# Inverse square roots of all norms: eleven VectorE instructions replaced by two on GpSimd

## What was changed

`rsqrt` and the addition of epsilon leave VectorE. GpSimd adds epsilon and raises to the power -0.5, in two instructions, for the local and segment norms of the first stage and the norms of the other stages. VectorE signals the variance and waits for the root. The first stage's variance also gets a shorter formula on VectorE. In the second stage GpSimd's addition `full` no longer waits for the first remainder of the same group. In the last norm, GpSimd's gathers of a group stand before the root of the group ahead of it.

```diff
+def pool_rsqrt(pool, y, v, eps, power, added, times):
+    pool.tensor_tensor(y, v, eps, ALU.add).then_inc(added, 1)
+    pool.wait_ge(added, times)
+    return pool.tensor_tensor(y, y, power, ALU.pow)
...
+        def deviation(n):
+            pool.wait_ge(var_done, n + 1)
+            pool_rsqrt(pool, row(sm, 7), row(sm, 5), eps[:, :], power[:, :], eps_added, 2 * n + 1).then_inc(dev_done, 1)
+
+        def seg_deviation(n):
+            pool.wait_ge(gvar_done, n + 1)
+            pool_rsqrt(pool, gsm[:, 1:2], gmv[:, 1:2], eps[:, 0:1], power[:, 0:1], eps_added, 2 * n + 2).then_inc(gdev_done, 1)
...
                         add_halves(n, 0)
                     elif p == 3:
                         keep_values(t, par, 1)
+                    elif p == 4:
+                        deviation(n)
                     elif p == 5:
                         gain(n, 0)
                     norm(t, p)
...
                         keep_values(n, 1 - par, 0)
+                    elif p == 7:
+                        seg_deviation(n)
...
         def variance(n, own, mark):
             own.wait(mark)
-            dve.tensor_tensor(row(sm, 0), st[:, :, 1], st[:, :, 4], ALU.add)
             dve.tensor_tensor(row(sm, 1), st[:, :, 1], st[:, :, 4], ALU.subtract)
-            m = own.done(dve.tensor_tensor(row(sm, 3), st[:, :, 2], st[:, :, 5], ALU.add))
-            own.wait(m)
-            dve.tensor_scalar(row(sm, 2), row(sm, 0), 0.5, None, ALU.mult)
-            dve.tensor_scalar(row(sm, 8), row(sm, 3), 1.0 / DH, EPS, ALU.mult, ALU.add)
-            m = own.done(dve.scalar_tensor_tensor(row(sm, 4), row(sm, 1), 0.25, row(sm, 1), ALU.mult, ALU.mult))
-            own.wait(m)
-            own.wait(own.done(dve.tensor_tensor(row(sm, 5), row(sm, 4), row(sm, 8), ALU.add)))
-            return own.done(rsqrt(own, row(sm, 5), row(sm, 7), row(sm, 6)))
+            own.wait(own.done(dve.tensor_tensor(row(sm, 3), st[:, :, 2], st[:, :, 5], ALU.add)))
+            dve.scalar_tensor_tensor(row(sm, 2), row(sm, 1), -0.5, st[:, :, 1], ALU.mult, ALU.add)
+            own.wait(own.done(dve.scalar_tensor_tensor(row(sm, 4), row(sm, 1), 0.25, row(sm, 1), ALU.mult, ALU.mult)))
+            dve.scalar_tensor_tensor(row(sm, 5), row(sm, 3), 1.0 / DH, row(sm, 4), ALU.mult, ALU.add).then_inc(var_done, 1)
...
 def layernorm(...)
-    own.wait(own.done(last))
-    own.wait(own.done(dve.tensor_scalar(ve, mv[:, :, 1], EPS, None, ALU.add)))
-    own.wait(own.done(rsqrt(own, ve, y, t)))
+    last.then_inc(var_done, 1)
+    dve.wait_ge(dev_done, times)
...
-        def group(g):
+        def group(g, last=False):
+            if not last:
+                deviation(2 * g + 2)
             for k in range(2):
                 pool.wait_ge(rot_done, 4 * g + 2 * k + 2)
-                pool.wait_ge(r1_done, 2 * g + k)
+                pool.wait_ge(r1_done, 2 * g)
                 pool.tensor_tensor(full[:, k, :], rot[:, k, 0, :], rot[:, k, 1, :], ALU.add).then_inc(full_done, 1)
-
+            if not last:
+                deviation(2 * g + 3)
```

More of the change, by code:

```diff
@@ L56, in is_first @@
     return isinstance(n, int) and n == 0
[L59 to L69, removed]
-            own.wait(own.done(last))
-    return last
+def pool_rsqrt(pool, y, v, eps, power, added, times):
+    pool.tensor_tensor(y, v, eps, ALU.add).then_inc(added, 1)
+    pool.wait_ge(added, times)
+    return pool.tensor_tensor(y, y, power, ALU.pow)
 def layer0_attention(nc, ctx, io, res):
@@ L183, in layer0_attention @@
     gv_landed = [sem(f"gv_landed{k}") for k in range(2)]
+    var_done = sem("var_done")
+    dev_done = sem("dev_done")
+    gvar_done = sem("gvar_done")
+    gdev_done = sem("gdev_done")
+    eps_added = sem("eps_added")
+    power, eps = sb("power", [P, H0]), sb("eps", [P, H0])
     dve_step = sem("dve_step")
-    DVE_STEPS = 37
+    DVE_STEPS = 12
     loads = [(wkv[:, :], io["wkv"]), (cosn[:, :, :], io["cosn"]), (sinn[:, :, :], io["sinn"]),
@@ L419, in _ @@
         seg_turn(0)
-        pe.wait_ge(zeroed, 5)
+        pe.wait_ge(zeroed, 7)
         pe.wait_ge(late, ALL_LATE)
@@ L547, in _ @@
         pool.wait_ge(zeroed, 4)
+        pool.memset(power[:, :], -0.5).then_inc(zeroed, 1)
+        pool.memset(eps[:, :], EPS).then_inc(zeroed, 1)
         pool.memset(spare[:, :], 0.0).then_inc(zeroed, 1)
@@ L608, in _ @@
         add_query(0, 1)
+        deviation(0)
         weigh(0)
@@ L611, in _ @@
         gain(0, 1)
-        pool.wait_ge(zeroed, 5)
+        seg_deviation(0)
+        pool.wait_ge(zeroed, 7)
         keep_values(0, 0, 0)
@@ L685, in variance, with normalise @@
             own.wait(mark)
-            dve.tensor_tensor(row(sm, 0), st[:, :, 1], st[:, :, 4], ALU.add)
             dve.tensor_tensor(row(sm, 1), st[:, :, 1], st[:, :, 4], ALU.subtract)
-            m = own.done(dve.tensor_tensor(row(sm, 3), st[:, :, 2], st[:, :, 5], ALU.add))
-            own.wait(m)
-            dve.tensor_scalar(row(sm, 2), row(sm, 0), 0.5, None, ALU.mult)
-            dve.tensor_scalar(row(sm, 8), row(sm, 3), 1.0 / DH, EPS, ALU.mult, ALU.add)
-            m = own.done(dve.scalar_tensor_tensor(row(sm, 4), row(sm, 1), 0.25, row(sm, 1), ALU.mult, ALU.mult))
-            own.wait(m)
-            own.wait(own.done(dve.tensor_tensor(row(sm, 5), row(sm, 4), row(sm, 8), ALU.add)))
-            return own.done(rsqrt(own, row(sm, 5), row(sm, 7), row(sm, 6)))
-        def normalise(n, half, own, mark):
-            own.wait(mark)
+            own.wait(own.done(dve.tensor_tensor(row(sm, 3), st[:, :, 2], st[:, :, 5], ALU.add)))
+            dve.scalar_tensor_tensor(row(sm, 2), row(sm, 1), -0.5, st[:, :, 1], ALU.mult, ALU.add)
+            own.wait(own.done(dve.scalar_tensor_tensor(row(sm, 4), row(sm, 1), 0.25, row(sm, 1), ALU.mult, ALU.mult)))
+            dve.scalar_tensor_tensor(row(sm, 5), row(sm, 3), 1.0 / DH, row(sm, 4), ALU.mult, ALU.add).then_inc(var_done, 1)
+        def normalise(n, half, own):
+            if half == 0:
+                dve.wait_ge(dev_done, n + 1)
             if not is_first(n):
@@ L750, in seg_variance, with seg_keys @@
             dve.memset(gsm[:, 7:8], 0.0)
[L751 to L759, removed]
+            dve.bn_aggr(gmv[:, :], gst[:, :]).then_inc(gvar_done, 1)
+        def seg_keys(n, own):
+            dve.wait_ge(gdev_done, n + 1)
             own.wait(own.done(dve.tensor_scalar(g1[:, :], g0[:, :], gmv[:, 0:1], gsm[:, 1:2], ALU.subtract, ALU.mult)))
@@ L793, in _ @@
         dve.wait_ge(consts, ALL_CONSTS)
-        dve.wait_ge(zeroed, 5)
+        dve.wait_ge(zeroed, 7)
         own = Tally(dve, dve_step, 0)
@@ L801, in _ @@
         stats(0, 0)
-        mark = variance(0, own, own.done(stats(0, 1)))
+        variance(0, own, own.done(stats(0, 1)))
         logits(0)
         seg_shift(0, own)
-        normalise(0, 0, own, mark)
-        normalise(0, 1, own, mark)
+        normalise(0, 0, own)
+        normalise(0, 1, own)
         seg_probs(0, own)
@@ L809, in _ @@
         seg_variance(0, own)
-        mark = seg_scale(0, own)
-        seg_keys(0, own, mark)
+        seg_keys(0, own)
         add_bias(0, 0)
@@ L843, in two_tiles @@
                         seg_weights(n)
-                    elif p == 7:
-                        scale_mark = seg_scale(n, own)
                     recips(t, p)
@@ L852, in two_tiles @@
                     elif p == 3:
-                        mark = variance(n, own, mark)
+                        variance(n, own, mark)
                     elif p in (4, 5):
-                        normalise(n, p - 4, own, mark)
+                        normalise(n, p - 4, own)
                         if p == 5:
@@ L860, in two_tiles @@
                     elif p == 7:
-                        seg_keys(n, own, scale_mark)
+                        seg_keys(n, own)
                 assert own.n == DVE_STEPS, own.n
@@ L875, with layernorm @@
 E, F = 8, 512
-def layernorm(own, src, dst, st, mv, ve, y, t, n=GT):
+def layernorm(own, src, dst, st, mv, y, t, var_done, dev_done, times, n=GT):
     dve = own.eng
@@ L959, in between_attentions @@
     stored = [sem(f"stored{k}") for k in range(2)]
+    var_done = sem("var_done_b")
+    dev_done = sem("dev_done_b")
+    eps_added = sem("eps_added_b")
+    power, eps = sb("power_b", [P, GT]), sb("eps_b", [P, GT])
     dve_step = sem("dve_step_b")
-    STEPS = 30
+    STEPS = 4
     loads = [(bout[:, :], io["bout"].to_broadcast([P, D])), (bv[:, :], io["bv"].to_broadcast([P, D])),
@@ L992, in _, with deviation @@
         pool.memset(v1[:, :, :, :], 0.0).then_inc(ones_done, 1)
-        def group(g):
+        pool.memset(power[:, :], -0.5).then_inc(ones_done, 1)
+        pool.memset(eps[:, :], EPS).then_inc(ones_done, 1)
+        pool.wait_ge(ones_done, 4)
+        def deviation(k):
+            pool.wait_ge(var_done, k + 1)
+            pool_rsqrt(pool, sv[:, 1, :], mv[:, :, 1], eps[:, :], power[:, :], eps_added, k + 1).then_inc(dev_done, 1)
+        def group(g, last=False):
+            if not last:
+                deviation(2 * g + 2)
```

(61 more changed lines are left out.)

## The computation

```python
# layer 0 attention, 16 heads of 64: queries see two windows of 128 keys and a summary key per 16 rows
lkv = _layernorm(look_around(kv), ln_local_g, ln_local_b)      # (x - m) * rsqrt(var + 1e-5) * g + b, per head
gkv = _layernorm(segment_sums(kv), ln_global_g, ln_global_b)
attn = softmax(concat(q @ gkv.T, q @ lkv.T)); out = attn @ concat(gkv, lkv)
...
x = _layernorm(x + L0_attn(x))
x = _layernorm(x + L0_ffn(x))          # ternary weights
x = _layernorm(x + L1_attn(x))         # 16 heads of 8, all keys
x = _layernorm(x + L1_ffn(x))          # RMS norm, then one of 8 experts per token
```

## The kernel as it stood

| | |
|---|---|
| measured, median of 3 | 2814.87 us |
| the profiled execution, its span | 2820.32 us, 2818.5 us |
| TensorE matmul busy | 2108.3 us (75%) |
| VectorE busy | 2043.8 us (73%), 5599 instructions |
| ScalarE busy | 1194.2 us (42%) |
| GpSimd busy | 911.8 us (32%), 1360 instructions |
| mean granted TensorE clock | 0.872 |

### One profiled run, no edit

How to read it: one execution, slowest core, us unless ns; L and a number is a source line. 1 busy time by engine, 2 the same in 40 slices (tenths; PEclk the granted TensorE clock), 3 DMA queues, 4 the chain that set the end, 5 groups by cost and what they waited for, 6 DMA issues and landing times. The chain is left out here.

```text
span 2818.5 us, 46690 instructions
## 1 busy us (share of the span) xinstructions
PE 2108.3 (75%) x12927; PEld 1067.4 (38%) x13007; DVE 2043.8 (73%) x5599; ACT 1194.2 (42%) x2441; POOL 911.8 (32%) x1360
## 2 busy tenths in 40 slices
PE   4778778777777777777744369999989999932591
PEld 2444444444554544444422212333223232231351
DVE  5776777777877777877757678888878888465135
ACT  1343444434444443443412206666656666710240
POOL 4555655555655555655511120000000000001204
PEclk9888998998998998998966659999999999965795
DMA  3000000000000000000011142121211210030112
GB/s 93 11 6 11 6 11 11 5 11 11 6 11 11 5 11 11 6 11 9 7 39 34 49 56 27 18 35 18 29 25 18 32 21 1 2 138 11 44 44 65
DMA packets 95955, 68.27 MB, mean 24 GB/s; under 512 B 50736, under 2 KB 82992, under 8 KB 95280
## 3 DMA queue, kind: packets, MB, share of 16 engines
q1 hardware_dynamic: 88128, 59.77, 10.3%
q0 software_dynamic: 2048, 4.20, 0.5%
q10 hardware_dynamic: 5616, 2.56, 0.3%
HBM read 49.16 MB, written 16.94 MB: 23 GB/s over the span
## 5 line engine op out<-in xcount | busy, mean ns | idle before, releaser
L1497 DVE TENSOR_REDUCE cmax<-ps_q 128x1 f32<-128x512 f32 x1024 | 641.3, 682 | 102.2 <-PE ps_q L1386 95.4
L1351 ACT ACTIVATE pT<-ps_t 128x1024 f32<-128x1024 f32 x512 | 496.5, 1021 | 342.1 <-PE ps_t L1402 337.5
L478 ACT ACTIVATE pr<-ps_s,nmax 128x320 f32<-128x320 f32 x512 | 265.6, 523 | 688.9 <-DVE nmax L781 688.9
L1386 PE MATMUL ps_q<-ka,qa 96*128 96x512 bf16 x1024 | 379.4, 401 | 55.6 <-DMA ka<-parts_dram 32.0
L591 POOL TENSOR_SCALAR pr<-pr,prec 128x320 f32<-128x320 f32 x512 | 315.5, 628 | 0.0
L552 POOL TENSOR_TENSOR spare<-spare 128x1 f32<-128x1 f32 x321 | 106.1, 331 | 619.8 <-DVE prec L786 608.8
L1402 PE MATMUL ps_t<-qa,ka 128*128 128x512 bf16 x945 | 289.6, 382 | 9.3 <-DMA qa<-mT 5.4
L1413 PE MATMUL ps_o<-pT,vg 128*32 128x512 f32 x2048 | 273.8, 607 | 0.4 <-ACT pT L1351 0.4
L1324 POOL COPY vg<-v 128x36 f32<-128x36 f32 (+1 forms) x128 | 20.7, 218 | 731.8 <-PE ps_o L1413 731.7
L781 DVE TENSOR_REDUCE nmax<-ps_s 128x2 f32<-128x640 f32 x256 | 208.1, 813 | 43.8 <-PE ps_s L366 38.8
L1386 PEld LDWEIGHTS ps_q<-ka,qa 96*128 96x128 bf16 x1024 | 85.2, 97 | 365.2 <-DVE cmax L1497 273.7
(11 more groups left out here) (256 smaller groups left out, 3466.8 us busy)
## 6 DMA issues: line engine op xcount, KB each, us to landing
qa<-parts_dram SPq DMA_DIRECT2D x144, 64.0 KB
ka<-parts_dram SPq DMA_DIRECT2D x144, 64.0 KB
gV<-gk_dram SPq DMA_DIRECT2D x66, 128.0 KB, 3.0
parts_dram<-part SPq DMA_DIRECT2D x16, 384.0 KB, 2.7
w<-in_w SPq DMA_DIRECT2D x2, 2048.0 KB, 10.4
xg<-xs_dram SPq DMA_DIRECT2D x40, 64.0 KB, 1.7
xs_dram<-zeros SPq DMA_DIRECT2D x39, 64.0 KB, 1.9
ys_dram<-yo ACTq DMA_DIRECT2D x39, 64.0 KB, 1.5
```

The costliest lines, as they stand in the source:

```text
L478: e = act.activation(pr[:, p % 2, a * KEYS:(a + 1) * KEYS], ps_s[p % 2][:, a, 0:KEYS], ACT.Exp, bias=nmax[:, p % 2, a:a + 1], scale=1.0, a ...
L1351: act.activation(pT[:, step % 2, 2 * k:2 * k + 2, :], ps_t[k][:, :, :], ACT.Exp, scale=SCALE1).then_inc(t_exp, 1)
L1386: pe.matmul(ps_q[bank(s, (kind, c))][:, :], qa[0:FULL, hg, a, k * P:(k + 1) * P], ka[0:FULL, hg, a, h * 512:(h + 1) * 512], start=True, st ...
L1497: dve.tensor_reduce(cmax[:, a, k, h:h + 1], ps_q[bank(s, (kind, c))][:, :], AX.X, ALU.max, negate=True).then_inc(unit_read, 1)
```

## Expected

The prediction took VectorE's chain to set the first stage. Some 70 us there, 24 and perhaps 12 us in the second stage and a few in routing made near 110 us less: 2705 us, range 2665 to 2790 us.

## On the chip

Change in run time: -3.0%.

The changed kernel took 2734.12 us (median of four runs, 2732.56 to 2736.89) beside 2819.83 us of the kernel before (2813.01 to 2825.25): a ratio of 0.9698, with a 95% interval of 0.967 to 0.9727. The forecast was 2705 us with a range of 2665 to 2790.

What follows compares the result with a forecast made beforehand.

Steps and rivals of the forecast that it cites:

- the two large terms: Roots leaving VectorE: some 70 us in the first stage, some 24 us in the second; dropped wait there: perhaps 12 us.
- the dropped wait: Second stage: the addition no longer waiting for the first remainder removes most of a 2.10 us idle, perhaps 12 us.
- two smaller steps: First stage, tile's end: the smaller root's move is neutral; last norm: the change gives nothing.
- what leaves the chain at the fifth maximum: First-stage tile: with variance and root shortened or moved off VectorE, the next maximum can start 3.6 us sooner.
- the power: First stage, GpSimd: addition and power of sixteen elements guessed at about 2 us, giving back 1.4 of 3.6 us.
- the smaller root at the tile's end is neutral: First stage: this root leaves VectorE but queues behind GpSimd's last normalisation, so it was counted as no gain or loss.
- the prediction's first step: First stage, 32 tiles of about 42 us: VectorE's chain sets it, and ScalarE, TensorE and GpSimd wait for that.
- the first stage's term: First stage: about 2.2 us a tile remain from VectorE's chain, in 32 tiles some 70 us.
- sixteen roots: Second stage: 2.38 us per norm on VectorE becomes about 0.9 us, some 24 us for sixteen norms.
- the last norm costs nothing: Last norm, at the kernel's end: the change was forecast to give nothing.
- The routing stage: Routing stage: the change was forecast to give a few us.

## Looking back

### Why the prediction held its direction, and where its sum was wrong

The kernel went from 2819.83 to 2734.12 us, 86 us less. The prediction said 110 us less (2705 us), with the measured time inside its range. The direction was right, and so was what the two large terms rest on, the roots that leave VectorE and the dropped wait; their sizes and two smaller steps were wrong, and that the number came so near is in part luck.

**The main cause.** Most of the gain comes from the first stage, from the two roots that left VectorE: with both put back there and all else left changed, the first stage is 1427.7 us long, 48 us more than with the change (1379.4 us). A tile loses 1.60 us by the moves. 0.86 us of it is there when the tile's last maximum starts, 0.53 of that by the local norm's root alone, which shortens VectorE's chain of maxima, normalisations and small instructions; 0.73 us comes behind it, where TensorE runs at a higher granted clock (0.74 in place of 0.54). The second share is the second stage's dropped wait: with GpSimd's wait for the first remainder put back that stage is 22 us longer. The first stage of the kernel before is 6.6 us longer still than that with both roots put back; its first five tiles hold this (221.4 against 213.8 us), and no run tells why.

**Right: what leaves the chain at the fifth maximum.** The fifth maximum of a tile stands behind the variance and the root on VectorE, and the prediction read that it could start 3.6 us sooner. It starts 7.06 us after the variance's start before and 3.42 us after it now. All of this is the root. The variance's shorter formula saved nothing: from its first instruction's start to its last one's end it took 3.27 us before (712.68 to 715.95) and 3.28 us after (724.43 to 727.71), although it has five instructions and not seven. Its first one, a subtraction, takes 1.83 us in both and now ends with a GpSimd multiplication that runs from 723.86 to 726.22; two of the other four take 0.65 and 0.55 us, each ending with another GpSimd instruction. At the kernel's start, where no GpSimd instruction runs beside them, the five take 0.17 to 0.19 us each. The Trainium skill (SBUF — State Buffer, "Who interferes with whom") says that a VectorE instruction with two SBUF inputs contends with a GpSimd instruction that reads SBUF, over a port pair that one of them holds exclusively. The trace agrees, with 1.83 us beside the multiplication against 0.19 us with nothing beside it.

**Wrong in size: the power.** The prediction guessed an addition and a power of sixteen elements at about 2 us, from a GpSimd addition of 512 elements in 1.26 us and a multiplication of one element in 0.67 us (most of these take about 0.2 us). They take 3.2 us (729.40 to 732.61), 2.91 of it the power. VectorE therefore waits 2.60 us and not 1.4, and at the first difference of the normalisation a tile has gained 1.0 us and not 2.2. That most of this wait is paid was shown by replacing the power with a multiplication: 2660.12 us, 74 us less, 2.25 us a tile.

**Wrong: the smaller root at the tile's end is neutral.** With the local norm put back on VectorE and only the segment norm's root on GpSimd, the kernel took 2737.49 us; with the segment norm put back and only the local root on GpSimd, 2734.09 us. Each alone shortens the first stage by 47 to 51 us, and both together by 48. The two gains overlap; the prediction gave all of it to one of them.

The overlap lies at the tile's end, where the prediction's first step, that VectorE's chain sets the stage, fails. Up to the tile's last maximum the two moves add up: 0.53 us by the local root, 0.33 by the segment root, 0.86 by both. From there TensorE starts on the next tile 3.41 us later whichever roots have moved, as it waits for ScalarE's copy of keys. What differs is how fast it then goes: to the copy of the segment keys it needs 3.79 us with both roots on VectorE, 2.66 with the local one alone moved, 2.68 with the segment one alone and 3.06 with both, at granted clocks of 0.54, 0.87, 0.96 and 0.74. So either move alone brings TensorE near the higher clock there, and the second takes part of that back. TensorE's idle time just ahead of this stretch is 3.08, 2.32, 2.27 and 2.59 us, longest where the clock is lowest; why the two moves together leave it longer than either alone stays open. That the segment root queues on GpSimd behind the last normalisation is not the reason: with it ahead of that normalisation the keys came 2.1 us sooner, and the kernel took 2731.00 us, only 3 us less.

**Luck in the first stage's term.** The sum had 2.2 us a tile from VectorE's chain, 70 us. Up to the last maximum the two roots gave 0.86 us, about 28 us in 32 tiles; another 0.73 us a tile, about 23 us, came from TensorE's clock, which the sum does not hold.

**Wrong in its parts: the second stage.** The prediction summed 24 us for sixteen roots and 12 us for the dropped wait. The stage gained 26.7 us. With the wait put back and the roots left on GpSimd, 22.0 us of it were lost again; the other 4.7 us are what is left for the roots, which were not put back by themselves. The wait had held back more than the 2.10 us idle before the second remainder from which the prediction took it: with it back, VectorE idles 2.03 us before the second remainder, and 0.87 and 0.29 us more before products of TensorE. And each root saves VectorE 0.97 us (1.41 us of waiting for 2.38 us of instructions), not 1.5, and with the wait back most of that is spent in those other waits.

**Wrong: the last norm costs nothing.** It grew by 7.4 us, from 59.1 to 66.5. GpSimd runs in order, and each of the first three groups' roots stands behind the next group's eight gathers; VectorE waits 6.74, 4.57, 4.55 and 2.03 us for the four roots. With that root put back on VectorE the last norm took 58.5 us. The routing stage, forecast at a few us, gained 0.7: its waits of 2.03 to 2.05 us replaced about 2.4 us of instructions.

The terms by the profiles: -55 us and not -70 in the first stage, -27 and not -36 in the second, -1 in the routing, +7 at the end. Another 8 us of the difference between the two profiles lie in layer 1 attention, whose code is the same.

### What to carry to other kernels

Before a piece of a chain moves to another engine, price it there with the operation itself: an addition's time is no measure of a power's, and what the piece takes there comes back as a wait wherever its result is needed soon. Look also at what stands ahead of it in the other engine's queue; eight gathers made a 1.9 us root into a 6.7 us wait. And when two changes shorten the same loop, put back each alone and both: here, in the first stage, either alone would have done.

### What the runs showed that I had not expected

The power on GpSimd costs a fixed part and a part for each element of a partition. Groups of instructions of GpSimd, the changed kernel, 200 to 1300 us and then 1300 us to the end (busy us, mean ns of one | idle):

```profile
L63 POOL TENSOR_TENSOR sm<-sm,power 128x16 f32<-128x16 f32 x27 | 78.6, 2911 | 2.1
L63 POOL TENSOR_TENSOR gsm<-gsm,power 128x1 f32<-128x1 f32 x27 | 15.1, 560 | 2.1
L61 POOL TENSOR_TENSOR sm<-sm,eps 128x16 f32<-128x16 f32 x26 | 5.7, 220 | 0.0
```

```profile
L63 POOL TENSOR_TENSOR svb<-svb,power_b 128x4 f32<-128x4 f32 x16 | 16.2, 1013 | 1.3
L63 POOL TENSOR_TENSOR svd<-svd,power_d 128x8 f32<-128x8 f32 x8 | 13.1, 1639 | 0.6
```

From one element to sixteen it grows by 2351 ns, 157 ns for each; 0.40 us are left as the fixed part, and four and eight elements fit (1.03 and 1.66 us by that, 1.01 and 1.64 measured). An addition of sixteen takes 0.22 us. So for sixteen elements the eleven small VectorE instructions are by themselves the cheaper root: at the start of the kernel before, with no GpSimd instruction beside them, they took 2.25 us (29.38 to 31.63) against 2.91 us of the power. In the tile they took 3.59 us (715.98 to 719.57), as two of them needed 0.48 and 1.20 in place of 0.17 us.

The second surprise is the overlap: two moves, worth 51 and 47 us alone, are worth 48 us together, because more than half of what each is worth alone comes behind the tile's last maximum (1.14 of 1.67 us, and 1.12 of 1.45 us), with TensorE's clock, and there the two do not add up.
